# First layer of a graph network: groups of edges taken in pairs on TensorE and ScalarE

### What is the reference?

```python
h = relu(edge_feat @ W1 + b1)                    # edge_feat: E x 32, h: E x 64
w = (h @ W2 + b2).reshape(e, 4, 8, 8)            # 256 weights for each edge
w_000, w_011, w_101, w_110 = (w[:, 0], w[:, 1], w[:, 2], w[:, 3])
s, v = node_attr[:, :8], node_attr[:, 8:].reshape(n, 8, 3)
s_e, v_e = s[src], v[src]
m0 = ALPHA * (einsum('ei,eio->eo', s_e * sh0[:, None], w_000) + C110 * einsum('eim,em,eio->eo', v_e, sh1, w_110))
m1 = ALPHA * (einsum('ei,em,eio->eom', s_e, sh1, w_011) + einsum('eim,eio->eom', v_e * sh0[:, None, None], w_101))
out0, out1 = segment_sum(m0, dst, n), segment_sum(m1, dst, n)
...
x = layernorm(x + layer0(x)); ...                # three more layers
```

### What was edited?

Two groups make a pair, with `half` as its number. TensorE's order becomes: weights of the pair (tiles 0 to 3 of its first group, the fifth tile of both, tiles 0 to 3 of the second), the hidden layer of the next pair in matmuls of 320 columns instead of 160, then the aggregation of the pair before. The fifth tiles of both groups share bank 6, in two halves, and both aggregates share bank 7. ScalarE does the ReLU for a pair at once. ReLU output, messages and one-hot matrices have four buffers; the last two move into the arena. VectorE still handles one group after the other, and adds two windows in the first group of each pair, those of the pair two before.

```diff
-        hidT = part(2 * E).rearrange("p (r e) -> p r e", r=2)
+        hidT = part(RING * E).rearrange("p (r e) -> p r e", r=RING)
...
+        msg0 = part(RING * T * 56).rearrange("p (r t f) -> p r t f", r=RING, t=T)
+        onehot0 = part(RING * T * W).rearrange("p (r t w) -> p r t w", r=RING, t=T)
...
-        msg0 = sb("msg0", [P, 2, T, 56])
...
+        def pair(q):
+
+            return [Turn(0, g, G) for g in range(2 * q, min(2 * q + 2, G))]
...
-            hid_ps = [bank(0, QUARTER), bank(1, QUARTER)]
-            w_ps = [[ps[:, (2 + 2 * r) * 512 + t * 256:(2 + 2 * r) * 512 + t * 256 + 256] for t in range(T - 1)] + [bank(6, 256)]
-                    for r in range(2)]
-            agg0_ps = bank(7)[0:56, 0:W]
+            w_ps = [[ps[:, (2 + 2 * r) * 512 + t * 256:(2 + 2 * r) * 512 + t * 256 + 256] for t in range(T - 1)]
+                    + [bank(6)[:, 256 * r:256 * r + 256]] for r in range(2)]
+            agg0_ps = [bank(7)[0:56, r * W:(r + 1) * W] for r in range(2)]
...
+            def hidden0(turns):
...
                 for k in range(2):
-                    last = pe.matmul(hid_ps[k], w1[64 * k:64 * k + 64, :], featT[64 * k:64 * k + 64, slot, :], start=True, stop=True)
+                    last = pe.matmul(bank(k, n * QUARTER), w1[64 * k:64 * k + 64, :],
+                                     featT[64 * k:64 * k + 64, slot:slot + n, :].rearrange("p r e -> p (r e)"), start=True, stop=True)
                 last.then_inc(hid_mm, 1)
...
+            def weights0(turns, acted, first_free, last_free):
+
+                def tile(turn, t):
+                    slot = turn.ring(0)[0]
+                    return pe.matmul(w_ps[slot % 2][t], hidT[0:65, slot, t * P:(t + 1) * P], w2[:, :], start=True, stop=True)
+                pe.wait_ge(hid_act, acted)
+                if first_free is not None:
+                    pe.wait_ge(prods, first_free)
+                for t in range(T - 1):
+                    last = tile(turns[0], t)
+                last.then_inc(w_mm, 1)
+                if last_free is not None:
+                    pe.wait_ge(prods, last_free)
+                for turn in turns:
+                    last = tile(turn, T - 1)
+                last.then_inc(w_mm, 1)
+                if len(turns) == 2:
+                    for t in range(T - 1):
+                        last = tile(turns[1], t)
                     last.then_inc(w_mm, 1)
...
-                t0 = Turn(0, 0, G)
-                hidden0(t0)
-                hidden0(t0.near(1))
...
-
-                def agg_before(turn, first=False):
-
-                    p = turn.near(-1)
-                    agg0(p, p.g, p.c % 2, p.c % 2, None if first else p.g)
-
-                def body(turn, first=False):
-                    hidden0(turn.near(1))
-                    weights0(turn)
-                    agg_before(turn, first)
...
+                def aggregate(turns, first=False):
+                    for turn in turns:
+                        wait_used(pe, turn, 0)
+                    pe.wait_ge(onehot_ready[0], turns[-1].g + 1)
+                    if not first:
+                        pe.wait_ge(added[0], past(turns[0].g))
+                    for turn in turns:
+                        slot = turn.ring(0)[0]
+                        for t in range(T):
+                            last = pe.matmul(agg0_ps[slot % 2], msg0[:, slot, t, :], onehot0[:, slot, t, :], start=(t == 0), stop=(t == T - 1))
+                    last.then_inc(agg_mm[0], 1)
...
+                def body(turns):
+                    weights(turns)
+                    hidden0([turn.near(2) for turn in turns])
+                    aggregate([turn.near(-2) for turn in turns])
+                pairs(pe, 2, FULL - 1, body)
...
+            def relu0(turns):
+                act.wait_ge(hid_mm, (turns[0].g if wide else turns[0].half) + 1)
+                slot, n = turns[0].ring(0)[0], len(turns)
+                hid = ps[:, 0:2 * 512].rearrange("p (b n) -> p b n", b=2)[:, :, 0:n * QUARTER].rearrange("p b (r n) -> p r b n", r=n)
+                out_h = hidT[0:64, slot:slot + n, :].rearrange("p r (h b n) -> p h r b n", h=2, b=2)
+                for h in range(2):
+                    act.activation(out_h[:, h, :, :, :], hid[64 * h:64 * h + 64, :, :, :], ACT.Relu, bias=b1[64 * h:64 * h + 64, :])\
+                       .then_inc(hid_act, 1)
...
-                    act.wait_ge(prods, past(turn.g * 2 - 2))
+                    act.wait_ge(prods, past(turn.half * 4 - 2 + 2 * (slot % 2)))
...
-                if not first:
-                    act.wait_ge(agg_mm[layer], past(turn.g - 1))
-                act.activation(onehot[:, turn.c % 2, :, :], apart[:, :, :], ACT.Relu, bias=unit[:, :], scale=-1.0)\
-                   .then_inc(onehot_ready[layer], 1)
+                if free is not None:
+                    act.wait_ge(agg_mm[layer], free)
+                act.activation(matrix, apart[:, :, :], ACT.Relu, bias=unit[:, :], scale=-1.0).then_inc(onehot_ready[layer], 1)
...
+                def body(turns, early=None):
+                    relu0(turns)
+                    for turn in turns:
+                        scale0(turn, early == 0)
+                        onehot_by_square(0, turn, onehot0[:, turn.ring(0)[0], :, :], None if early is not None else past(turn.half - 1))
...
+                if wide:
+                    done = (turn.g * 2 + 1, turn.g * 2 + 2)
+                else:
+                    done = ((turn.half * 3 + 1, turn.half * 3 + 2), (turn.half * 3 + 3, None))[turn.c % 2]
                 x, _ = source0(turn)
                 vec = vs[:, turn.c % 2, :, :].rearrange("p t (m i) -> p t m i", m=3)
                 for part_, (lo, hi) in enumerate(((0, T - 1), (T - 1, T))):
                     n = hi - lo
                     w = w_ps[turn.c % 2][part_]
-                    v.wait_ge(w_mm, turn.g * 2 + part_ + 1)
+                    if done[part_] is not None:
+                        v.wait_ge(w_mm, done[part_])
...
-                msg = msg0[:, turn.c % 2, :, :]
+                msg = msg0[:, turn.ring(0)[0], :, :]
...
-                def step(turn, first=False, last=False):
-                    p = turn.near(-1).g
-                    if not first:
-                        node = base_of(p)
+                def add_pair(turns):
+
+                    nodes = [base_of(turn.g) for turn in turns]
+                    for turn, node in zip(turns, nodes):
+                        add(0, turns[0].half, node, 56, agg0_ps[turn.c % 2])
+
+                def step(turn, adds=None, last=False):
                     v.wait_ge(scaled, turn.g + 1)
                     products0(turn)
                     if not last:
                         dot_terms(turn.near(1))
-                    if first:
+                    if adds:
+                        add_pair(adds)
+                    else:
                         v.drain()
-                    else:
-
-                        add(0, p, node, 56, agg0_ps)
                     channel_sums(turn)
                     if not last:
                         dots(turn.near(1))
                     v.drain()
                     outer0(turn)
+
+                def body(turns, last=False):
+                    step(turns[0], [turns[0].near(-4), turns[0].near(-3)], last and len(turns) == 1)
+                    if len(turns) == 2:
+                        step(turns[1], None, last)
+                halves = (G + 1) // 2
                 dot_terms(Turn(0, 0, G))
```

More of the change, by code:

```diff
@@ L49, in g, with half @@
         return self.i * RING + self.c
+    @property
+    def half(self):
+        return self.i * (RING // 2) + self.c // 2
     def near(self, d):
@@ L72, in graph_kernel @@
     LINES = NT // P + 1
-    PACED = min(LINES, (G - 2) // RING)
+    PACED = max(0, min(LINES, (2 * (G // 2) - 4) // RING))
     PARTS = [(k, at, min(STEP, lo + size - at)) for k, (lo, size) in enumerate(LAST) for at in range(lo, lo + size, STEP)]
@@ L312, in groups, with pairs @@
                 body(Turn(0, g, G))
+        FULL = G // 2
+        def pair(q):
+            return [Turn(0, g, G) for g in range(2 * q, min(2 * q + 2, G))]
+        def pairs(eng, lo, hi, body):
+            n = max(0, 2 * hi - 2 * lo) // RING
+            if n:
+                with eng.Fori(0, n) as i:
+                    for c in range(2 * lo, 2 * lo + RING, 2):
+                        body([Turn(i, c, G), Turn(i, c + 1, G)])
+            for q in range(lo + 2 * n, hi):
+                body(pair(q))
         def windows(eng, turn, body):
@@ L663, in between @@
                 if stage == 2:
+                    if wide:
+                        pool.memset(stack[64:128, :, :], 0.0)
                     pool.memset(stack[32:64, :, :], 0.0).then_inc(stack_zero, 1)
@@ L723, in hidden0 @@
+            agg0_ps = [bank(7)[0:56, r * W:(r + 1) * W] for r in range(2)]
+            def hidden0(turns):
+                slot = turns[0].ring(0)[0]
+                for turn in turns:
```

(114 more changed lines are left out.)

### What does the profiler show before the change?

How to read it: one execution, slowest core, us unless ns; L and a number is a source line. 1 busy time by engine, 2 the same in 40 slices (tenths; PEclk the granted TensorE clock), 3 DMA queues, 4 the chain that set the end, 5 groups by cost and what they waited for, 6 DMA issues and landing times.

```text
span 20569.0 us, 336007 instructions
## 1 busy us (share of the span) xinstructions
PE 16939.3 (82%) x72708; PEld 13162.0 (64%) x72708; DVE 9378.9 (46%) x32252; ACT 7800.3 (38%) x22046; POOL 15056.8 (73%) x15653
## 2 busy tenths in 40 slices
PE   8999999988888888666666667888888888788875
PEld 5777777778888887555555545555555555555553
DVE  7888888842222222666666652222222222222223
ACT  5666666643333333222222223333333333333332
POOL 6777777767777777777777767777777777777774
PEclk9999999965555555555556555555555555555555
DMA  2112111111111111222222222222222222222223
GB/s 45 40 40 41 40 32 27 27 21 17 17 17 17 17 17 17 41 41 41 41 41 41 41 56 76 76 76 76 76 76 77 77 76 76 76 76 76 76 76 114
DMA packets 1790671, 1045.48 MB, mean 51 GB/s; under 512 B 1164959, under 2 KB 1569664, under 8 KB 1790466
## 3 DMA queue, kind: packets, MB, share of 16 engines
q1 hardware_dynamic: 1241538, 593.18, 11.5%
q0 software_dynamic: 520000, 415.40, 11.5%
q10 hardware_dynamic: 29088, 36.42, 0.5%
HBM read 940.90 MB, written 102.47 MB: 51 GB/s over the span
## 4 chain that ended last, share of the span: by engine, by line
PE 42%; POOL 19%; DMA 18%; issue 14%; DVE 3%; DVEq 2%; ACT 1%; POOLq 0%; SPq 0%; ACTq 0%
PE ps L737 14%; DMA xs<-rows,idx 9%; POOL xs L618 9%; DMA arena<-flows,idx 7%; POOL flows L652 6%; PE ps L1022 5%; PE ps L892 4%; POOL arena L635 4%; PE ps L749 4%; PE ps L1020 3%; PE ps L982 3%; PE ps L724 3%; PE ps L838 2%; DVE arena L1624 1%; PE ps L1043 1%
## 5 line engine op out<-in xcount | busy, mean ns | idle before, releaser
L618 POOL DMA_INDIRECT xs<-rows,idx x6250 | 5937.3, 950 | 1940.8 <-issue 1798.9
L618 POOL DMA_INDIRECT xs<-in_x,idx x3125 | 2950.6, 944 | 1278.7 <-issue 1238.8
L652 POOL DMA_INDIRECT flows<-arena,back_idx x3125 | 3076.5, 984 | 966.8 <-issue 947.0
L635 POOL DMA_INDIRECT arena<-flows,idx x3125 | 3034.8, 971 | 987.7 <-issue 898.0
L1452 DVE TENSOR_TENSOR S<-ps,S 32x64 f32 (+1 forms) x1875 | 395.4, 211 | 5853.6 <-PE ps L1030 3629.3
L737 PE MATMUL ps<-w,arena 65*128 65x256 f32 x6250 | 2896.8, 650 | 0.0
L846 PEld LDWEIGHTS ps<-onehot,arena 128*128 128x128 f32 (+1 forms) x12500 | 2693.6, 327 | 0.2 <-issue 0.2
L846 PE MATMUL ps<-onehot,arena 128*128 128x64 f32 (+1 forms) x12500 | 2646.3, 409 | 0.0
L737 PEld LDWEIGHTS ps<-w,arena 65*128 65x128 f32 x6250 | 1997.8, 332 | 654.3 <-DVE arena L1498 198.8
L892 PE MATMUL ps<-ident,xs 128*64 128x128 f32 x6250 | 1404.2, 406 | 666.7 <-DMA xs<-rows,idx 665.4
L1171 ACT ACTIVATE arena<-iota,rel 128x64 f32<-128x64 f32 x6250 | 1628.1, 335 | 219.5 <-issue 218.7
(11 more groups left out here) (187 smaller groups left out, 25219.1 us busy)
## 6 DMA issues: line engine op xcount, KB each, us to landing
dst_row<-in_dst_tp SPq DMA_DIRECT2D x1250, 160.0 KB
arena<-in_src_tp SPq DMA_DIRECT2D x625, 320.0 KB
xs<-rows,idx POOLq DMA_INDIRECT x6250
arena<-in_featT SPq DMA_DIRECT2D x625, 80.0 KB
xs<-in_x,idx POOLq DMA_INDIRECT x3125
arena<-flows,idx POOLq DMA_INDIRECT x3125
flows<-arena,back_idx POOLq DMA_INDIRECT x3125, 2.1
idx<-in_src SPq DMA_DIRECT2D x2500, 2.5 KB
```

The lines of the kernel that those rows point to most:

```text
L618: pool.indirect_dma_start(xs[:, slot, t * w:(t + 1) * w], None, rows[layer][:, :], bass.IndirectOffsetOnAxis(ap=idx[:, slot, t:t + 1], axi ...
L635: pool.indirect_dma_start(xs3[:, slot, at:at + hi - lo], None, flows[slot // 2][:, :], bass.IndirectOffsetOnAxis(ap=idx[:, slot, t:t + 1], ...
L652: pool.indirect_dma_start(flows[slot // 2][:, :], bass.IndirectOffsetOnAxis(ap=back_idx[:, slot, t:t + 1], axis=0), held(slot)[:, t, :], N ...
```

### What were the times without the change?

| | |
|---|---|
| time, median of 3 | 20559.26 us (20554.41 to 20560.58) |
| profiled execution, its own time | 20570.84 us |
| span of its profile | 20569.0 us |
| busy share of the span: PE, DVE, ACT, POOL | 82%, 46%, 38%, 73% |
| granted TensorE clock, share of full speed, over the span | 0.629 |
| DMA | 1045.48 MB, 51 GB/s |

### What was predicted before the run?

TensorE, never resting, was taken to bound the first layer; saved batch starts of 0.30, 0.14 and 0.05 us, together 0.49 us a pair times 312 pairs, give 153 us: likeliest 20,405 us, range 20,300 to 20,530.

### What happened to the run time?

The kernel now needs 1.1% less time.

| | before | after |
|---|---|---|
| median time, us | 20558.50 (4 runs, 20554.41 to 20560.58) | 20324.35 (4 runs, 20322.84 to 20332.13) |
| ratio, 95% interval | | 0.9886 (0.9872 to 0.9900) |
| first layer, us a pair of groups | 13.29 | 12.53 |

What follows compares the result with a forecast made beforehand.

Steps and rivals of the forecast that it cites:

- TensorE never rests and sets the layer's time before: First layer, kernel before: TensorE works 6.65 us a group with no wait between; VectorE is busy 5.65, the gathers 6.21.
- The saving is 0.49 us a pair: First layer, TensorE: 0.30 us from weights, about 0.14 from aggregation, 0.05 from hidden layer, of a 13.29 us pair.
- The batch starts are what the change saves, on the path: First layer, TensorE: arithmetic stays, a batch starts once per pair instead of per group; 312 pairs save 153 us.
- GpSimd's floor of 12.42 us a pair caps the saving at 270 us: First layer, GpSimd: gathers at 1.24 us each, 6.21 us for a group's five, limit the gain to 270 us.
- The new order stalls nobody: First layer: fifth tiles wait for products done 3 us earlier, aggregation lags one pair, ScalarE has 4 us slack a pair.
- VectorE's address reads stand exposed in mid-step: First layer, VectorE: reads and bunched adds cost 2.3 us a pair, pair 13.6 us, kernel 20,655 us; slower 0.08.

### Why was the prediction right in direction and short in size?

The main cause of the 234 us is that TensorE no longer sets the pace of the first layer. Before, it worked without a rest at 1.2 GHz, 13.29 us a pair; after, the pair takes 12.53 us, which is the time of ten gathers on GpSimd at 1.253 us each, and VectorE's waits for TensorE fell from 252.0 to 4.2 us in 2000 us. Two things take TensorE off the path at once, 0.79 us of its work saved a pair and spells at 2.4 GHz; the spells alone are shown to be enough. With one gather of five replaced by a plain copy the kernel took another 0.9% less (ratio 0.9795 against 0.9886), which shows that the gathers hold the time now.

- *TensorE never rests and sets the layer's time before.* Right. Where the kernel before got more TensorE work, each weight tile twice, the time rose by the full amount, to 23216 us where 23222 had been worked out.
- *The saving is 0.49 us a pair: 0.30 for weights, 0.14 for the aggregation, 0.05 for the hidden layer; 20,405 us.* The term that was mis-sized is the hidden layer's. The weights of a pair take 8.82 us where two batches took 9.12, 0.30 as forecast; the aggregation 2.32 where it was 2.50, 0.18; the hidden layer 1.37 where it was 1.68, 0.31 and not 0.05. With matmuls of 160 columns again, but side by side, it still takes 1.37 us, so this too is a saved batch start. Together 0.79 us instead of 0.49.
- *The batch starts are what the change saves, on the path.* Not needed for the result, as the new order with one weight tile of each pair computed twice shows: with 0.86 us of TensorE work given back to each pair, 13.37 us at 1.2 GHz, the kernel kept its time, ratio 0.9885. What carried it there is the granted clock, which the prediction did not consider. In the new order TensorE runs for spells at 2.4 GHz, twenty records of weight matmuls in 4.60 us instead of 8.90. By the sums either of the two would bring TensorE to the pace of the gathers: 12.51 us a pair at the slow clock, or 13.37 us with spells at the full one. The second was run; the first, the saved work without the spells, was not.
- *GpSimd's floor of 12.42 us a pair caps the saving at 270 us.* Right in kind, and reached: 12.53 us, with a gather at 1.253 us instead of the 1.242 of the next layer. VectorE is busier beside it, 91% for 29%; that this is the reason is not shown.
- *The new order stalls nobody.* Right for the engines that matter: VectorE waited 4.2 us for TensorE in 2000 us, and GpSimd under 1 us for anybody. TensorE itself now rests 10% of the time, 115 us of the 2000 for edge attributes; beside the gathers that costs nothing.
- *VectorE's address reads stand exposed in mid-step; if they and the bunched adds cost 2.3 us a pair, the kernel gets slower.* They did not cost that, and they are hardly exposed. VectorE's idle time before the adds is 0.67 us a pair in the kernel after. With one gather of five gone, VectorE setting the pace and the reads in the same place, it is 0.19 us, and it stays 0.19 us when the reads are moved away. What the place is worth showed when they went to the start of the step: 1.4 us of idle time a pair, and a kernel 2.2% slower than with four gathers alone.

What makes the clock rise is shown in part. In the old order rests did not: with 3.14 us of rest every fourth group the time was 21058.89 us, where 21058 had been worked out for 1.2 GHz throughout. Long batches of weights did not: 8.90 us each, none faster. With the small matmuls of the old order doubled, so that 3.7 us of them stand between two batches of weights, batches at 2.4 GHz appeared, and the kernel took 20678 us where 1.2 GHz gives 21780. The new order has just such a stretch, the hidden layer of a pair and the aggregation of a pair in one, 3.69 us. The share of the small matmuls in TensorE's work does not tell the kernels apart: it is 31% before (2.09 of 6.65 us), where the clock never rose, and 28% (3.69 of 13.37 us) with the added weight tile in the new order, where it rose. With the hidden layer moved into the middle of the weights, or with a wait cut into them, the full clock came less often (14% of the steps between weight matmuls for 26%) and the times were 20689 and 20593 us, but it still came, and both changes also made other engines wait. So more small matmuls between the weights were enough in the old order, but an unbroken stretch of 3.7 us is not the only way: with the hidden layer moved there is none. Why the new order rises where the old one does not stays open.

### What carries over to other kernels?

Read the pace of TensorE from the spacing of its matmuls before anything else, and ask at which of its two clocks a saturated stage runs: a stage that is 100% busy may be so because its clock is at half. When work is regrouped, work out the floor of the next engine first (here ten gathers of 1.25 us); it told more of the result than the sum of saved batch starts. What a register read on VectorE costs hangs on its place: it was hidden behind a wait before, cost no visible time in mid-step behind the products once VectorE set the pace, and 1.4 us a pair at the start of the step.

### What did the runs show of the hardware?

- In the kernel before, a TensorE that was busy for 4,100 us on end stayed at 1.2 GHz throughout, ten matmul records of 256 columns in 4.63 us. The Trainium skill, page "TensorE: Matmul & The Clock Gate", section "What's actually happening", has it that the default is the throttled state and that activity releases the throttle. By that rule the kernel before would have run at 2.4 GHz; the trace disagrees. Busy time alone does not decide: with its small matmuls doubled the same order ran at a mean granted clock of 0.73, with TensorE busy 89% of the time.
- The clock can rise after 40 us without a rest: from 3010.53 to 3050.22 us, with one weight tile of each pair computed twice in the new order, the batches took 9.76, 9.76, 9.76 and then 5.02 us.
- The column of the granted clock said 1.00 in the first layer of the kernel before, where the matmuls ran at half the pace. The same page of the Trainium skill, section "Seeing it yourself", warns that the clock events of traces can be unreliable; the trace agrees, with ten records of weight matmuls in 4.63 us under a column of 1.00, and ten in 2.43 us where the same order with its small matmuls doubled had its spells at the full clock.
- At 1.2 GHz the hidden layer costs 0.84 us a group when other matmuls stand between two of them, and 1.37 us for two side by side, in eight records of 160 columns as in four of 320.
